# Moving the power sums of the autocorrelation from GpSimd to VectorE, with one operand in PSUM

**Profile.** One profiled execution on the slowest core, in us unless ns is written; L12 is line 12 of the kernel. 1 busy time (PEld: TensorE's weight loads), 2 busy tenths in 40 slices (PEclk: granted clock), 3 DMA queues, 4 the chain that ended last, 5 costly groups with the idle time before them and its releaser, 6 DMA issues.

```text
span 823.4 us, 14417 instructions
## 1 busy us (share of the span) xinstructions
PE 760.9 (92%) x4732; PEld 642.1 (78%) x4732; DVE 638.1 (78%) x1493; ACT 369.8 (45%) x686; POOL 420.6 (51%) x414
## 2 busy tenths in 40 slices
PE   2957789999999999999999999999998999999997
PEld 2746668887878878878887888878887888888876
DVE  2266778788889788898788788888887798888852
ACT  3455435435554445444554445445553444444311
POOL 0122474654557554754577554755567455555510
PEclk9875889999999999999999999999999999999999
DMA  7758688877878988876978879877978878886621
GB/s 197 232 185 247 209 254 256 268 200 228 273 241 254 265 252 242 269 243 196 294 243 274 231 227 279 249 250 212 282 244 269 214 251 270 263 272 209 204 81 52
DMA packets 65662, 193.08 MB, mean 234 GB/s; under 512 B 13548, under 2 KB 23180, under 8 KB 62612
## 3 DMA queue, kind: packets, MB, share of 16 engines
q0 software_dynamic: 23040, 83.90, 34.3%
q1 hardware_dynamic: 31988, 72.93, 30.8%
q10 hardware_dynamic: 10560, 35.33, 11.1%
HBM read 117.41 MB, written 50.33 MB: 204 GB/s over the span
## 4 chain that ended last, share of the span: by engine, by line
PE 45%; DVE 25%; DMA 14%; issue 6%; ACT 5%; POOL 3%; SPq 1%; ACTq 0%; POOLq 0%; DVEq 0%
PE o_ps L537 23%; DMA rolled<-y_d,off 12%; DVE row L1115 7%; DVE eo_lo L1056 4%; PE h_ps L677 4%; PE x_ps L666 2%; PE t_ps L611 2%; PE x_ps L562 2%; PE t_ps L634 2%; PE x_ps L544 2%; DVE row L1227 2%; PE c_ps L537 2%; DVE idx L1076 1%; PE t_ps L621 1%; DVE x_lo L1056 1%
## 5 line engine op out<-in xcount | busy, mean ns | idle before, releaser
L1317 POOL DMA_INDIRECT rolled<-y_d,off x160 | 195.5, 1222 | 272.1 <-DVE mirror L1083 125.7
L1115 DVE SCALAR_TENSOR_TENSOR row<-rolled,weight,row 128x1024 f32<-128x1024 f32 x160 | 222.9, 1393 | 38.0 <-DMA rolled<-y_d,off 34.2
L537 PE MATMUL o_ps<-wt_hi,x_hi 128*128 128x512 f32 x512 | 217.7, 425 | 0.6 <-ACT o_ps L933 0.6
L537 PE MATMUL o_ps<-wt_lo,x_hi 128*128 128x512 f32 x512 | 203.1, 397 | 0.0
L537 PE MATMUL o_ps<-wt_hi,x_lo 128*128 128x512 f32 x512 | 203.0, 396 | 0.0
L537 PEld LDWEIGHTS o_ps<-wt_hi,x_hi 128*128 128x128 f32 x512 | 96.7, 189 | 25.4 <-issue 5.7
L537 PEld LDWEIGHTS o_ps<-wt_hi,x_lo 128*128 128x128 f32 x512 | 96.5, 188 | 23.2
L537 PEld LDWEIGHTS o_ps<-wt_lo,x_hi 128*128 128x128 f32 x512 | 97.1, 190 | 15.7
L1337 POOL TENSOR_TENSOR eo<-turn 1x128 f32<-1x128 f32 x32 | 26.2, 820 | 84.4 <-ACT turn L904 84.4
L666 PEld LDWEIGHTS x_ps<-mix,row 128*128 128x128 f32 x512 | 62.8, 194 | 2.8
L677 PE MATMUL h_ps<-aw,turn 128*128 128x136 f32 x512 | 64.6, 279 | 0.0
(11 more groups left out here) (170 smaller groups left out, 1387.4 us busy)
## 6 DMA issues: line engine op xcount, KB each, us to landing
y_d<-y ACTq DMA_DIRECT2D x64, 512.0 KB
row<-in_x SPq DMA_DIRECT2D x32, 512.0 KB, 7.4
out<-row SPq DMA_DIRECT2D x32, 512.0 KB, 4.4
adapter<-g_hi SPq DMA_DIRECT2D x62, 256.0 KB, 5.0
adapter<-g_lo SPq DMA_DIRECT2D x31, 256.0 KB, 6.1
r<-in_L_cond_A SPq DMA_DIRECT2D x60, 64.0 KB
r<-in_L_cond_B SPq DMA_DIRECT2D x56, 64.0 KB
rolled<-y_d,off POOLq DMA_INDIRECT x160, 6.7
```

The costliest lines, as they stand in the source:

```text
L537: last = pe.matmul(dst, a, b, start=start and n == 0, stop=stop and n == len(todo) - 1, skip_group_check=seeded_dst)
L1115: dve.scalar_tensor_tensor(rows[:, :], from_buffer[:, :], weight[:, n:n + 1], rows[:, :], ALU.mult, ALU.add).then_inc(sum_step, 1)
L1317: pool.indirect_dma_start(out=rolled[at % RB][:, :], out_offset=None, in_=y2_d[u], in_offset=bass.IndirectOffsetOnAxis(ap=off[s % 2][:, n: ...
```

**Starting point.**

| | before |
|---|---|
| time, median of 3 runs (lowest to highest) | 817.42 us (814.57 to 824.22) |
| profiled execution: its time / its span | 825.18 us / 823.4 us |
| PE busy (TensorE matmul) | 760.9 us, 92% |
| DVE busy (VectorE) | 638.1 us, 78% |
| POOL busy (GpSimd) | 420.6 us, 51% |
| ACT busy (ScalarE) | 369.8 us, 45% |
| mean granted clock of TensorE | 0.971 of full speed |
| chain that ended last, by engine | PE 45%, DVE 25%, DMA 14%, issue 6%, ACT 5%, POOL 3% |

**Reference program.**

```python
Bx  = einsum('bni,bri->bnr', x, B[ids]);  a = einsum('bnr,bor->bno', Bx, A[ids])
f   = rfft(a);  corr = irfft(f * conj(f))             # autocorrelation of every row
w, delay = top_k(corr, int(log(1024)))                # 6 delays
x   = x + sum_k softmax(w)[k] * roll(a, delay[k])
h   = einsum('bct,bcd->bdt', x, W[condition])
x   = x + h @ W_base.T + b_base + 2.0 * routed_experts(h, top 2 of 8)
```

**Patch.** ScalarE squares the spectrum in two halves, one into the SBUF tile `turn`, the other into the PSUM tile `c_ps`, which later takes the correlation. `powers` moves to VectorE and reads one operand of each wide sum in PSUM. GpSimd keeps the two even sums `uv` that VectorE made before. `b_times_x`, `bx_repeated`, `spectrum` and `adapter_out` stand one chunk earlier on TensorE. On VectorE `bx_masked` and `stack_low` stand one `add_rolled` earlier and `eo_low` stands before the third `add_rolled`; on ScalarE `y_store` stands before the copy of `ht_hi`.

```diff
-        TOPS, RS, FS = 15, 9, 5
+        TOPS, RS, FS = 15, 9, 6
...
+        cos2 = c_ps[:, :].rearrange("p (a h r) -> p a h r", a=2, h=2)
...
             def adapter_out(s, u):
-                pe.wait_ge(sq_out, s + 1)
+                pe.wait_ge(sq_out, 2 * s + 2)
...
+                    if c == 0 and attn:
+                        b_times_x(s, u, i)
                     if c == 1 and attn:
-                        b_times_x(s, u, i)
+                        bx_repeated(s)
                     if c == 2 and attn:
-                        bx_repeated(s)
-                    if c == 2 and u == 0 and prep:
+                        spectrum(s, u, i)
+                    if c == 3 and u == 0 and prep:
...
-                    if c == 3 and attn:
-                        spectrum(s, u, i)
...
-                    if c == 4 and attn:
+                    if c == 3 and attn:
                         adapter_out(s, u)
...
             def square(s):
                 act.wait_ge(spec_mm, s + 1)
-                act.activation(turn[:, :], t_ps[:, :], ACT.Square).then_inc(sq_out, 1)
+                act.activation(turn[:, 0:4 * P], t_ps[:, 4 * P:], ACT.Square).then_inc(sq_out, 1)
+                if s > 0:
+                    act.wait_ge(top_step, TOPS * (s - 1) + 2)
...
+                act.activation(c_ps[:, :], t_ps[:, 0:4 * P], ACT.Square).then_inc(sq_out, 1)
...
+            def powers(s):            # VectorE
...
+                dve.wait_ge(sq_out, 2 * s + 1)
+                if s > 0:
+                    dve.wait_ge(eo_h, s)
+                step(dve.tensor_tensor(eo[0:1, 2, :], sin2[0:1, 0, 0, :], sin2[0:1, 0, 1, :], ALU.add))
+                step(dve.memset(sin2[0:1, 0, :, :], 0.0))
+                dve.wait_ge(sq_out, 2 * s + 2)
+                step(dve.tensor_tensor(cos2[:, :, 0, :], cos2[:, :, 0, :], sin2[:, :, 0, :], ALU.add), False)
+                step(dve.tensor_tensor(sin2[:, :, 1, :], cos2[:, :, 1, :], sin2[:, :, 1, :], ALU.add))
+                if s > 0:
+                    dve.wait_ge(uv_out, 2 * s)
+                step(dve.tensor_tensor(ev[:, :, :], cos2[:, :, 0, :], sin2[:, :, 1, :], ALU.add), False)
+                step(dve.tensor_tensor(eo[:, 0:2, :], cos2[:, :, 0, :], sin2[:, :, 1, :], ALU.subtract), False)
...
             def eo_low(s):
-                dve.wait_ge(fold_step, FS * s + FS)
-                dve.tensor_tensor(uv[:, 0, :], ev[:, 0, :], ev[:, 1, :], ALU.add).then_inc(uv_out, 1)
-                dve.tensor_tensor(uv[:, 1, :], ev[:, 0, :], ev[:, 1, :], ALU.subtract).then_inc(uv_out, 1)
                 dve.wait_ge(eo_h, s + 1)
...
             def slot(s, u, i):        # VectorE
...
                     router(t, 0)
+                if attn:
+                    bx_masked(s)
                 if has(m):
                     add_rolled(m, 3)
                 if attn:
-                    bx_masked(s)
+                    stack_low(s)
                 if has(m):
                     add_rolled(m, 4)
-                if attn:
-                    stack_low(s)
                 if has(t):
                     router(t, 1)
+                if attn:
+                    powers(s)
                 if has(last):
                     weights(last)
                     add_y(last)
...
+                if attn:
+                    eo_low(s)
                 if has(last):
                     add_rolled(last, 2)
-                if attn:
-                    eo_low(s)
...
-            def powers(s):            # GpSimd
-                pool.wait_ge(sq_out, s + 1)
...
-                step(pool.tensor_tensor(eo[0:1, 2, :], sq[0:1, 1, 0, :], sq[0:1, 1, 1, :], ALU.add), False)
-                pool.wait_ge(fold_step, n[0])
-                step(pool.memset(sq[0:1, 1, 0:2, :], 0.0))
-                step(pool.tensor_tensor(turn[:, 0:4 * P], turn[:, 0:4 * P], turn[:, 4 * P:], ALU.add))
-                step(pool.tensor_tensor(ev[:, :, :], pw[:, :, 0, :], pw[:, :, 1, :], ALU.add), False)
-                step(pool.tensor_tensor(eo[:, 0:2, :], pw[:, :, 0, :], pw[:, :, 1, :], ALU.subtract), False)
+            def even_sums(s):
+                pool.wait_ge(fold_step, FS * s + 5)
                 if s > 0:
+                    pool.wait_ge(corr_mm, s)
+                pool.tensor_tensor(uv[:, 0, :], ev[:, 0, :], ev[:, 1, :], ALU.add).then_inc(uv_out, 1)
+                pool.tensor_tensor(uv[:, 1, :], ev[:, 0, :], ev[:, 1, :], ALU.subtract).then_inc(uv_out, 1)
```

More of the change, by code:

```diff
@@ L169, in tiles @@
         x2 = turn[:, :].rearrange("p (k r) -> p k r", k=KC)
-        sq = turn[:, :].rearrange("p (b g r) -> p b g r", b=2, g=4)
-        pw = turn[:, 0:4 * P].rearrange("p (a h r) -> p a h r", a=2, h=2)
+        sin2 = turn[:, 0:4 * P].rearrange("p (a h r) -> p a h r", a=2, h=2)
         s_t = sb("s_t", [STK, P], F32R)
@@ L591, in adapter_out0 @@
             def adapter_out0():
-                pe.wait_ge(sq_out, 1)
+                pe.wait_ge(sq_out, 2)
                 for h in range(2):
@@ L903, in square @@
                 act.wait_ge(spec_mm, s + 1)
-                act.activation(turn[:, :], t_ps[:, :], ACT.Square).then_inc(sq_out, 1)
+                act.activation(turn[:, 0:4 * P], t_ps[:, 4 * P:], ACT.Square).then_inc(sq_out, 1)
+                if s > 0:
+                    act.wait_ge(top_step, TOPS * (s - 1) + 2)
+                else:
+                    act.wait_ge(st_out, 2)
+                act.activation(c_ps[:, :], t_ps[:, 0:4 * P], ACT.Square).then_inc(sq_out, 1)
             def y_copy(s):
@@ L920, in eo_high @@
             def eo_high(s):
-                act.wait_ge(fold_step, FS * s + FS)
+                act.wait_ge(fold_step, FS * s + 5)
                 if s > 0:
@@ L925, in eo_high @@
                 copy(eo[MROWS - 1:MROWS, 2, :], ev[0:1, 1, :]).then_inc(mid_row, 1)
+                act.wait_ge(fold_step, FS * s + FS)
                 act.wait_ge(mid_row, s + 1)
@@ L967, in slot @@
                     b_out(g)
+                if attn:
+                    y_store(s, u)
                 if has(t):
@@ L972, in slot @@
                     act.activation(ht_hi[:, :], ht_ps, ACT.Copy).then_inc(ht_h, 1)
-                if attn:
-                    y_store(s, u)
                 if attn:
@@ L1171, in w_low, with step @@
                         wt_hi[:, 4 * h:4 * h + 4, m * P:(m + 1) * P]).then_inc(w_l, 1)
+            def powers(s):
+                n = [FS * s]
+                def step(ins, wait=True):
+                    ins.then_inc(fold_step, 1)
+                    n[0] = n[0] + 1
+                    if wait:
+                        dve.wait_ge(fold_step, n[0])
+                dve.wait_ge(sq_out, 2 * s + 1)
[10 more added lines that the diff above has]
+                step(dve.tensor_tensor(eo[:, 0:2, :], cos2[:, :, 0, :], sin2[:, :, 1, :], ALU.subtract), False)
             def eo_low(s):
-                dve.wait_ge(fold_step, FS * s + FS)
-                dve.tensor_tensor(uv[:, 0, :], ev[:, 0, :], ev[:, 1, :], ALU.add).then_inc(uv_out, 1)
-                dve.tensor_tensor(uv[:, 1, :], ev[:, 0, :], ev[:, 1, :], ALU.subtract).then_inc(uv_out, 1)
                 dve.wait_ge(eo_h, s + 1)
@@ L1245, in _ @@
             w_low(1)
+            dve.wait_ge(cleared, 1)
+            powers(0)
             w_low(2)
@@ L1255, in _ @@
             top_delays(0, 0)
+            w_low(3)
+            powers(1)
             weights(0)
             add_y(0)
-            w_low(3)
             add_rolled(0, 0)
@@ L1271, in _ @@
             w_low(5)
+            powers(2)
             add_rolled(0, 3)
@@ L1319, in gather @@
                                             ).then_inc(rolled_in[at % RB], 16)
-            def powers(s):
[L1323 to L1328, removed]
-                        pool.wait_ge(fold_step, n[0])
-                pool.wait_ge(sq_out, s + 1)
-                if s > 0:
-                    pool.wait_ge(eo_h, s)
-                    pool.wait_ge(eo_l, 2 * s)
-                    pool.wait_ge(uv_out, 2 * s)
-                step(pool.tensor_tensor(eo[0:1, 2, :], sq[0:1, 1, 0, :], sq[0:1, 1, 1, :], ALU.add), False)
-                pool.wait_ge(fold_step, n[0])
-                step(pool.memset(sq[0:1, 1, 0:2, :], 0.0))
-                step(pool.tensor_tensor(turn[:, 0:4 * P], turn[:, 0:4 * P], turn[:, 4 * P:], ALU.add))
-                step(pool.tensor_tensor(ev[:, :, :], pw[:, :, 0, :], pw[:, :, 1, :], ALU.add), False)
-                step(pool.tensor_tensor(eo[:, 0:2, :], pw[:, :, 0, :], pw[:, :, 1, :], ALU.subtract), False)
+            def even_sums(s):
+                pool.wait_ge(fold_step, FS * s + 5)
+                if s > 0:
+                    pool.wait_ge(corr_mm, s)
+                pool.tensor_tensor(uv[:, 0, :], ev[:, 0, :], ev[:, 1, :], ALU.add).then_inc(uv_out, 1)
+                pool.tensor_tensor(uv[:, 1, :], ev[:, 0, :], ev[:, 1, :], ALU.subtract).then_inc(uv_out, 1)
             def slot(s, u, i):
@@ L1348, in slot @@
```

(9 more changed lines are left out.)

**Estimate beforehand.** The prediction took TensorE to bound the kernel, so only its idle time could be won. From 817.4 us it subtracted 10.6 (correlation wait) and added 2.5 (halved square): about 809 us, range 800 to 819.

**Outcome.** Change in run time: +2.4%.

The changed kernel takes 838.05 us (median of 4 runs, 837.47 to 838.59), the kernel before on the same chip 818.23 us (4 runs, 814.57 to 824.22). The ratio is 1.0235, with a 95% interval from 1.0172 to 1.0297: about 20 us slower, outside the range given and on the other side of no change.

The account below looks back on a forecast made before the run.

Parts of the forecast that it names:

- TensorE close to its limit, about 3% to win: In the loop TensorE is busy 87.2 of 90 us, so only its idle time, about 3%, can be won.
- The price of the sums: On VectorE, a sum of 256 columns takes 0.43 us, so the four power sums take 1.7 us.
- TensorE's experts, which wait for VectorE's `ht_lo`, go on waiting 7.4 us: At the experts' matmuls: about 1.7 us net more VectorE work per slot ahead of `ht_lo` leaves the 7.4 us wait unchanged.
- The rival, that 1.7 us more of work per slot on VectorE cost TensorE 0.6 us per slot, 832 us: VectorE hands over `ht_lo` and `x_lo` later; TensorE loses about 0.6 us net per slot: 832 us; slower by over 1%, chance 0.12.
- The 10.6 us at the correlation go: TensorE's 10.6 us wait at the correlation, for VectorE's low part of the power sums, disappears because the sums are ready earlier.
- The square in two halves costs 2 to 3 us: On ScalarE the square takes 2 x 0.595 instead of 1.03 us, delaying the adapter's output: 2 to 3 us in all.

**Why the prediction was wrong.**

The main cause of the loss: VectorE's power sums were put ahead of `add_y`, the last reader of the single tile `y` (the adapter's output), so ScalarE could copy the next tile's `y` only 1.6 to 3.5 us after its data was ready. ScalarE's copies `ht_hi` and `eo_hi` stand behind that copy, and TensorE's experts and correlation wait for what VectorE makes of them. With a second tile `y`, and VectorE's program unchanged, the kernel took 820.11 us in place of 838.05; with `add_y` put ahead of the sums it took 820.35 us; the kernel before took about 818 to 820 us.

Point by point:

- **TensorE close to its limit, about 3% to win.** This held: in a mid-loop stretch it was busy for 87.2 of 90 us before and for 86.0 after, so the loss is idle time of TensorE.
- **The price of the sums.** Four sums of 256 columns were put at 0.43 us each and measured 0.41 to 0.43 us. The halves of the square, put at 0.595 us, measured 0.60 and 0.59 us.
- **TensorE's experts, which wait for VectorE's `ht_lo`, go on waiting 7.4 us.** This is the step that failed and turned the sign. VectorE's 2 us were weighed as an amount of work, part of it filling waits, and only against `ht_lo` and `x_lo`, which come later in VectorE's list. What stands right behind the sums was not looked at: `add_y`, which frees a tile for ScalarE. In the loop of the kernel before, `add_y` ended 0.2 to 1.9 us ahead of the matmuls that the copy of `y` waits for; in the changed kernel it ended 1.6 to 3.4 us behind them. Part of this comes from attention's matmuls being a chunk earlier, and that part went with no loss: with the change's reorderings alone, the sums left on GpSimd, the copy was up to 1.6 us late, and the kernel took 817.66 us. The wait for `ht_lo` came to 18.7 us. The work was also under-counted: the two small sums that VectorE gave up stood behind `ht_lo` in its list, so that about 2.2 us, not 1.7, were put ahead of it in a slot.
- **The rival, that 1.7 us more of work per slot on VectorE cost TensorE 0.6 us per slot, 832 us.** (0.6 us in each of 32 slots is 19 us, which from 817.4 gives 837 us.) It had the direction and the place where TensorE waits, but not the reason: with the same work on VectorE, busy for 674.6 us against 638.1 before, and `add_y` first, the time was within 0.4% of the time before by the interval.
- **The 10.6 us at the correlation go.** This term of the sum failed too. The wait did shrink, to 3.6 us, and to 0.7 and 0.3 us in the kernels with `add_y` first and with two tiles `y`. The time that should have come with it did not: those two kernels took 820.35 and 820.11 us, not 809, with ratios of 1.0012 and 1.0019 and lower ends of 0.9983 and 0.9988. The wait is seen to have moved: attention one chunk earlier brings a wait of 6 to 10 us for `bx`, which VectorE makes behind the finding of the delays (3.8 us in one slot), and which the sum left out. With the reorderings alone, the correlation's wait fell to 0.6 us, that for `bx` was 8.5 us, and the time was 817.66 us. With the sums on VectorE behind `add_y`, all other orders kept as in the kernel before gave 8.9 us at the correlation, no wait for `bx` in the list of TensorE's waits and 819.43 us; the orders of the change gave 0.7 us, 6.3 us for `bx` and 820.35 us. The sum also took waits of a profiled execution of 825.18 us from a median of 817.42, and its 10.6 us may be more than is usual; that is argued, not shown.
- **The square in two halves costs 2 to 3 us.** TensorE's weight loads waited 2.6 us for the second half, 16 times in the loop, as forecast. The waits of its matmuls hold no row for it, so no run shows that it cost time.

The Trainium skill, "Perfetto Trace Analysis", section "Optimization Strategy", says that the same gap coming back throughout a stretch, on the engine that should be saturated, can mean too little memory for the next tile, as in the number of buffers. These traces agree on the gap and the buffer, but not on the engine: ScalarE's gap ahead of the copy of `y` came back 28 times in the loop, 94.1 us in all, and a second tile took it away. The gap stood on an engine that was busy for 44% of the span; TensorE showed it as a wait for something else.

**What to carry to other kernels.**

When work is put into an engine's list, look at what stands right behind it and which buffer that frees, not only at what is computed there: a last reader that is delayed stops the next writer on another engine. In the profile of the changed kernel this was a wait with no named releaser ("issue") ahead of a write into a tile that has one copy (with the reorderings alone the last reader was named); put the reader's end beside the writer's start in the timeline. How close such a release is to being needed can be read before the change is made, and a reordering of two operations or a second buffer then adds no work to any engine. And a wait that goes is time won only if no other takes its place: here the wait at the correlation was traded for one at `bx`.

**What was not expected of the hardware.**

VectorE's four wide sums with one operand in PSUM each took the same time, within 3 ns, in every one of the 32 tiles of the changed kernel, while `eo_lo`, of the same size with both operands in SBUF, ranged from 0.42 to 3.39 us in the same execution (two lines of its trace, of the first of these sums and of `eo_lo`; min/median/max ns):

```profile
L1195 DVE TENSOR_TENSOR c_ps<-c_ps,turn x32: 433/433/433, 38.2 to 770.2; 128x256 f32<-128x256 f32 x32
...
L1062 DVE TENSOR_TENSOR eo_lo<-eo,eo_hi x32: 415/426/3392, 45.2 to 777.8; 128x256 fp32r<-128x256 f32 x32
```

One `eo_lo` of 3.38 us began at 426.04 us; from 425.66 to 429.1 us GpSimd was issuing a gather and then adding and subtracting rows of 511 columns. The Trainium skill, "SBUF — State Buffer", section "Who interferes with whom", says that a VectorE instruction with two SBUF inputs contends with GpSimd's reads of SBUF, and one with at most one, outside the modes that use both pairs of ports, does not. The rows of this kernel agree. For three of the sums they test little, as GpSimd mostly waits for these very sums while they run. During the fourth GpSimd starts a sum of two SBUF operands, 0.17 us into it in 31 of 32 tiles, and it too took 413 to 416 ns. The contention did not decide the time: with ScalarE's copy `ht_hi` put back ahead of the stores of `y`, `eo_lo` took 0.60 us in the mean instead of 1.17 us, and the kernel 838.44 us; in the kernel before it took 1.29 us.
